# Near corrections of 156 queries for each 32 keys, and a far switch in the middle of a key tile

**Trace summary.** How to read it: one execution, slowest core, us unless ns; L and a number is a source line. 1 busy time by engine, 2 the same in 40 slices (tenths; PEclk the granted TensorE clock), 3 DMA queues, 4 the chain that set the end, 5 groups by cost and what they waited for, 6 DMA issues and landing times. The chain is left out here.

```text
span 1606.3 us, 34915 instructions
## 1 busy us (share of the span) xinstructions
PE 1405.1 (87%) x13104; PEld 944.9 (59%) x13104; DVE 1131.9 (70%) x2645; ACT 877.2 (55%) x1252; POOL 438.7 (27%) x419
## 2 busy tenths in 40 slices
PE   2875579999998999999999996699999999999565
PEld 1664134443443434444444434699999999999454
DVE  3555889888898989999999920366666666666367
ACT  2322037766676767777777774355555555555311
POOL 7541317777634353000000000011111111111254
PEclk8888569999999999999999998799999999999777
DMA  3573554345466654332133004655555555555498
GB/s 107 192 205 128 144 159 70 75 82 98 94 156 182 205 146 81 49 49 36 24 42 49 5 9 156 246 151 152 157 158 156 151 153 151 154 158 159 118 255 226
DMA packets 191231, 204.18 MB, mean 127 GB/s; under 512 B 83614, under 2 KB 165408, under 8 KB 188898
## 3 DMA queue, kind: packets, MB, share of 16 engines
q1 hardware_dynamic: 174386, 131.22, 34.9%
q0 software_dynamic: 15968, 59.12, 11.1%
q10 hardware_dynamic: 720, 11.67, 1.8%
HBM read 137.54 MB, written 64.14 MB: 126 GB/s over the span
## 5 line engine op out<-in xcount | busy, mean ns | idle before, releaser
L898 ACT ACTIVATE probs<-sc 128x1024 f32<-128x1024 f32 x512 | 523.3, 1025 | 227.9 <-PE sc L814 174.0
L930 DVE CUSTOM_DVE_ANT_0 biased<-sm,bias_qk 128x512 bf16<-128x512 f32 x640 | 415.9, 688 | 52.2 <-PE sm L773 43.3
L1071 PE MATMUL gu<-w_all,x_hi 128*128 x1136 | 292.6, 330 | 2.9 <-DVE x_lo L1175 2.9
L1048 POOL DMA_INDIRECT y_dram<-ys,row_of x71 | 68.4, 963 | 818.5 <-ACT ys L1147 818.5
L800 PE MATMUL sc<-stack 64*128 64x512 f32 x1024 | 258.5, 501 | 13.7 <-DMA stack<-maxT 13.2
L773 PE MATMUL sm<-stack 62*128 62x512 f32 x1024 | 235.4, 456 | 38.6 <-DVE rowmax L930 19.5
L933 DVE TENSOR_REDUCE rowmax<-sm 128x1 f32<-128x512 f32 x384 | 247.3, 686 | 13.1 <-PE sm L773 4.5
L800 PEld LDWEIGHTS sc<-stack 64*128 64x128 f32 x1024 | 96.0, 184 | 223.1 <-issue 189.1
L1071 PEld LDWEIGHTS gu<-w_all,x_hi 128*128 128x128 f32 x1136 | 202.1, 190 | 3.7 <-issue 3.5
L1071 PE MATMUL gu<-w_all,x_lo 128*128 x568 | 184.3, 324 | 0.0
L1188 DVE TENSOR_TENSOR h_lo<-ht,h_hi 128x384 fp32r<-128x384 f32 x142 | 72.6, 552 | 156.6 <-ACT h_hi L1140 156.6
(11 more groups left out here) (169 smaller groups left out, 1867.1 us busy)
## 6 DMA issues: line engine op xcount, KB each, us to landing
wd_raw<-w_dn_in SPq DMA_DIRECT2D x142, 384.0 KB, 3.9
stack<-qk_dram SPq DMA_DIRECT2D x192, 128.0 KB, 6.1
qk_dram<-w_gu SPq DMA_DIRECT2D x32, 512.0 KB, 3.0
w_raw<-w_gu_in POOLq DMA_DIRECT2D x8, 1408.0 KB, 7.3
w_split<-w_all POOLq DMA_DIRECT2D x4, 2816.0 KB, 10.4
w_all<-w_split ACTq DMA_DIRECT2D x4, 2816.0 KB, 20.2
xs_dram<-w_gu POOLq DMA_DIRECT2D x18, 512.0 KB, 3.3
xs<-xs_dram SPq DMA_DIRECT2D x71, 128.0 KB, 3.3
```

What stands on the lines that cost most here:

```text
L898: nc.scalar.activation(probs[:, step % 2, 2 * hp:2 * hp + 2, :], sc[:, 2 * hp:2 * hp + 2, :], ACT.Exp, scale=1.0 / SCALE_INV).then_inc(sem ...
L930: nc.vector.tensor_tensor_reduce(biased[:, slot], sm[:, slot, :], bias_qk[:, at:at + HALF], 1.0, LOWEST, ALU.add, ALU.max, to).then_inc(se ...
L1071: last = nc.tensor.matmul(gu[:, 2 * j + which, 0:IC], x[:, k, :], w_all[:, bass.ds(e * (2 * GK) + at, IC)], start=(i == 0), stop=(i == 3 * ...
```

**Starting point.**

| what | value |
|---|---|
| profiled execution | 1609.01 us, span 1606.3 us |
| TensorE busy over the span | 1405.1 us, 87% |
| VectorE busy over the span | 1131.9 us, 70% |
| ScalarE busy over the span | 877.2 us, 55% |
| GpSimd busy over the span | 438.7 us, 27% |
| 500 to 700 us (attention): TensorE, VectorE, ScalarE busy | 189.87, 176.18, 137.45 us of 200 |
| 500 to 700 us: granted TensorE clock | 0.98 |
| 20 to 60 us (projection): TensorE, GpSimd busy | 24.67, 27.64 us of 40 |
| L219 fill of v_tail with ones, at 7.73 us: busy | 3.76 us |
| L814 near corrections: matmuls, busy, mean of one | 2560, 112.8 us, 254 ns |
| L930 maxima with bias table | 640, 415.9 us, 688 ns |

**Reference program.**

```python
xn = _layernorm(x)
Q, K, V = (xn @ W.T + b for each), split into 16 heads of 16
scores = einsum('bhqd,bhkd->bhqk', Q, K) / sqrt(16)
pos = jnp.arange(T)[None, :] - jnp.arange(T)[:, None]
idx = jnp.clip(pos + 125 // 2, 0, 124)
scores = scores + sigmoid(et_gate) * time_bias[:, :, idx] + is_gate
context = softmax(scores) @ V
out = x + context @ Wo.T + bo + experts(xn)     # router softmax, top 2 of 8, silu(gate) * up, down
```

**Patch.** The near correction of a group of 32 keys covers its own 156 queries, from 62 before its first key to 62 past its last, where before all four groups of a key tile covered the same 252 queries; where such a window is empty its matmul is not issued (2304 instead of 2560 in all). At key tile 0 every group still begins at query 0. The far rows now switch from one end of the bias to the other at the middle of a key tile. The bias row is therefore made relative to both ends (two rows of 450, four later operations on 900 elements), and the table for the maxima is spread by six transfers from rows of 900 values, with a second small table for key tile 0 of the maxima. The table of near corrections is loaded by nine transfers in place of three. The bias buffers are carved out of v_tail, so the fill of v_tail with ones moves from the start of GpSimd's program to a place ahead of the normalisation of chunk 3, and VectorE waits for it at chunk 4. The number of maxima with a bias table and the work of VectorE and ScalarE in attention stay as they are.

```diff
--- before.py
+++ after.py
@@ -71,10 +71,13 @@
 TBLEN = 448
 TBW = TBLEN + 2
 
-BQ = 2 * T - P
-BQ_NEAR = T - P - REACH
-BQ_W = 2 * P + REACH
-FAR_FROM = P - REACH
+BQ_FROM = 3 * P
+BQ = 3 * HALF - BQ_FROM
+BQ_NEAR = T - P - BQ_FROM - REACH
+BQ_W = P + 2 * REACH
+SWITCH = P // 2
+NEAR_Q = 32 + 2 * REACH
+NEAR_W = P + 2 * REACH
 STACK = 2 * 2 * T
 CONSTS = ["anti", "tri", "iota8", "steps", "tile_after", "token_rows"]
 
@@ -118,9 +121,12 @@
         wvr = carve([KT, D + E], FP32)
         parts = carve([PSLOTS, 2, HALF], FP32R)
         masks = mem["masks"] = carve([2, T], FP32)
-        bias = carve([TBW], FP32)[0:2]
-        bias32 = carve([TBW], FP32)[0:2]
-        bias_parts = carve([3 * TBW // 2], FP32)[0:2].bitcast(BF16).rearrange("p (c t) -> p c t", c=3)
+        carve_bias = carver(mem["v_tail"], 0)
+        bias = carve_bias([TBW], FP32)[0:2]
+
+        bias32 = carve_bias([2, TBW], FP32)[0:2]
+        rest = carve_bias([2, TBW], FP32)[0:2]
+        bias_parts = carve_bias([3 * TBW], FP32)[0:2].bitcast(BF16).rearrange("p (c e t) -> p c e t", c=3, e=2)
         xhi, xlo = (mem["stacks"][2][:, w].rearrange("p h (s k t) -> p s (h k) t", s=2, k=KT // 2) for w in range(2))
         wqk_hi = sb("wqk_hi", [P, KT, 2 * D], FP32R)
         wqk_lo = sb("wqk_lo", [P, KT, 2 * D], FP32R)
@@ -215,34 +221,49 @@
             for side, at in enumerate((0, TBLEN - 1)):
                 pool.dma_start(bias[:, TBLEN + side:TBLEN + side + 1],
                                io["time_bias"][0:1, at:at + 1].partition_broadcast(2)).then_inc(sem["bias_loaded"], 16)
-            for tile in (mem["v_head"], mem["v_tail"]):
-                nc.gpsimd.memset(tile[:], 1.0).then_inc(sem["ones_ready"], 1)
+            nc.gpsimd.memset(mem["v_head"][:], 1.0).then_inc(sem["ones_ready"], 1)
             normalise(0)
             link, _ = linker(pool, sem["bias_chain"])
             pool.wait_ge(sem["bias_loaded"], 48)
             pool.wait_ge(sem["gates_loaded"], 32)
             pool.wait_ge(sem["sig_ready"], 3)
             link(nc.gpsimd.tensor_scalar(bias[:], bias[:], sig[:, 2:3], gates[:, 1:2], ALU.mult, ALU.add))
-            link(nc.gpsimd.tensor_scalar(bias32[:], bias[:], bias[:, TBLEN:TBLEN + 1], SCALE_INV, ALU.subtract, ALU.mult))
-            pool.dma_start(mem["bias32_dram"], bias32[0:1, :]).then_inc(sem["bias32_stored"], 16)
+            for end in range(2):
+                link(nc.gpsimd.tensor_scalar(bias32[:, end], bias[:], bias[:, TBLEN + end:TBLEN + end + 1], SCALE_INV,
+                                             ALU.subtract, ALU.mult))
+            pool.dma_start(mem["bias32_dram"], bias32[0:1]).then_inc(sem["bias32_stored"], 16)
             link(nc.gpsimd.tensor_copy(bias_parts[:, 0], bias32[:]))
-            link(nc.gpsimd.tensor_tensor(bias[:], bias32[:], bias_parts[:, 0], ALU.subtract))
-            link(nc.gpsimd.tensor_copy(bias_parts[:, 1], bias[:]))
-            link(nc.gpsimd.tensor_tensor(bias_parts[:, 2], bias[:], bias_parts[:, 1], ALU.subtract))
-            pool.dma_start(mem["bias_dram"].rearrange("c s t -> s c t"), bias_parts[:]).then_inc(sem["bias_stored"], 16)
+            link(nc.gpsimd.tensor_tensor(rest[:], bias32[:], bias_parts[:, 0], ALU.subtract))
+            link(nc.gpsimd.tensor_copy(bias_parts[:, 1], rest[:]))
+            link(nc.gpsimd.tensor_tensor(bias_parts[:, 2], rest[:], bias_parts[:, 1], ALU.subtract))
+            pool.dma_start(mem["bias_dram"].rearrange("c s e t -> s c e t"), bias_parts[:]).then_inc(sem["bias_stored"], 16)
             normalise(1)
             rise = mem["bias32_dram"]
             pool.wait_ge(sem["bias32_stored"], 16)
             pool.dma_start(rise_end[:], bass.AP(rise.tensor, rise.offset + TBLEN + 1, [[0, P], [1, 1]]))\
                 .then_inc(sem["end_spread"], 16)
-            pool.dma_start(mem["bias_rows"], bass.AP(rise.tensor, rise.offset, [[0, P], [1, TBW]]))\
+            pool.dma_start(mem["bias_rows"], bass.AP(rise.tensor, rise.offset, [[0, P], [1, 2 * TBW]]))\
                 .then_inc(sem["bias_rows_set"], 16)
             link(nc.gpsimd.memset(mem["bias_qk"][:], 0.0))
+            link(nc.gpsimd.memset(mem["bias_q0"][:], 0.0))
             pool.wait_ge(sem["bias_rows_set"], 16)
             rows = mem["bias_rows"]
-            pool.dma_start(mem["bias_qk"][:, BQ_NEAR:BQ_NEAR + BQ_W],
-                           bass.AP(rows.tensor, rows.offset + P + 1, [[TBW - 1, P], [1, BQ_W]]))\
-                .then_inc(sem["bias_spread"], 16)
+
+            def spread(table, at, queries, first, last, end):
+
+                start = queries.start * (2 * TBW - 1) + P + 1 + first + end * TBW
+                pool.dma_start(table[queries, at + first:at + last],
+                               bass.AP(rows.tensor, rows.offset + start,
+                                       [[2 * TBW - 1, queries.stop - queries.start], [1, last - first]]))\
+                    .then_inc(sem["bias_spread"], 16)
+
+            every = slice(0, P)
+            spread(mem["bias_qk"], BQ_NEAR, every, 0, REACH, 0)
+            spread(mem["bias_qk"], BQ_NEAR, slice(SWITCH, P), REACH, REACH + P, 0)
+            spread(mem["bias_qk"], BQ_NEAR, slice(0, SWITCH), REACH, REACH + P, 1)
+            spread(mem["bias_qk"], BQ_NEAR, every, REACH + P, BQ_W, 1)
+            spread(mem["bias_q0"], -REACH, every, REACH, REACH + P, 0)
+            spread(mem["bias_q0"], -REACH, every, REACH + P, BQ_W, 1)
             pool.wait_ge(sem["end_spread"], 16)
             pool.wait_ge(sem["masks_loaded"], 32)
             link(nc.gpsimd.tensor_copy(rise_split[:, 0:1], rise_end[:]))
@@ -251,8 +272,9 @@
             link(nc.gpsimd.tensor_tensor(rise_pick[:, 2:3], rise_pick[:, 0:1], rise_pick[:, 1:2], ALU.add))
             normalise(2)
             fixed_rows(nc, mem, sem, 0)
-            pool.wait_ge(sem["bias_spread"], 16)
-            nc.gpsimd.memset(mem["bias_qk"][0:FAR_FROM, BQ_NEAR + P + REACH:BQ_NEAR + BQ_W], 0.0)
+            pool.wait_ge(sem["bias_spread"], 16 * 6)
+            pool.wait_ge(sem["bias_stored"], 16)
+            nc.gpsimd.memset(mem["v_tail"][:], 1.0).then_inc(sem["ones_ready"], 1)
             for c in range(3, NC):
                 normalise(c)
                 if c == 4:
...
@@ -460,8 +484,11 @@
     loads = []
     for j in range(3):
         rows = slice(32 * j, 32 * j + 32)
-        fall = parts.offset + (2 * j + 1) * TBW
-        loads.append((mem["near"][rows], bass.AP(parts.tensor, fall + 96, [[1, 32], [-32, 4], [1, 256]])))
+        for at, first, last, end in ((0, 0, REACH + SWITCH, 1), (0, REACH + SWITCH, NEAR_W, 0),
+                                     (NEAR_W - REACH, REACH, NEAR_W, 0)):
+            fall = parts.offset + ((2 * j + 1) * 2 + end) * TBW
+            loads.append((mem["near"][rows, :, at + first:at + last],
+                          bass.AP(parts.tensor, fall + 96 + first, [[1, 32], [-32, 4], [1, last - first]])))
     return loads
 
 
@@ -616,10 +643,15 @@
 
 
 
-def near_queries(i, half):
-
-    lo, hi = max(P * i - REACH, HALF * half), min(P * i + P + REACH, HALF * half + HALF)
-    return lo - HALF * half, hi - lo, lo - (P * i - REACH)
+def near_queries(i, half, g):
+
+    first = P * i - REACH
+    lo, hi = max(first + 32 * g if i else 0, HALF * half), min(first + 32 * g + NEAR_Q, HALF * half + HALF)
+    return lo - HALF * half, hi - lo, lo - first + (0 if i else NEAR_W - REACH)
+
+
+def is_near(i, half):
+    return any(near_queries(i, half, g)[1] > 0 for g in range(4))
 
 
 def load_tile(mem, sem, queue, t):
...
@@ -794,23 +826,25 @@
...
             def near_scores(step, hp):
 
                 half, i = step // QT, step % QT
-                at, width, col = near_queries(i, half)
-                if width <= 0:
+                if not is_near(i, half):
                     return
                 for h in (2 * hp, 2 * hp + 1):
                     for g in range(4):
+                        at, width, col = near_queries(i, half, g)
+                        if width <= 0:
+                            continue
                         last = nc.tensor.matmul(sc[32 * g:32 * g + 32, h, at:at + width], anti[0:96, :],
                                                 near[0:96, g, col:col + width], start=False, stop=True,
                                                 skip_group_check=True)
@@ -926,8 +960,9 @@
                 dve.wait_ge(sem["max_scores"], taken[0])
                 to = rowmax[:, u % 2, s, hp, j, half:half + 1]
                 if max_near(j, half):
-                    at = T - P - P * j + HALF * half
-                    nc.vector.tensor_tensor_reduce(biased[:, slot], sm[:, slot, :], bias_qk[:, at:at + HALF], 1.0,
+                    at = T - P - P * j + HALF * half - BQ_FROM
+                    table = bias_qk[:, at:at + HALF] if j else mem["bias_q0"][:]
+                    nc.vector.tensor_tensor_reduce(biased[:, slot], sm[:, slot, :], table, 1.0,
```

(20 more changed lines are left out.)

**Forecast.** The prediction took TensorE to bound attention: 20 us saved there, less 9 us lost in the projection behind GpSimd's table work, made 11 us less. It forecast 1598 us, range 1587 to 1609.

**Effect.** Faster: a run takes 0.92% less time than it did.

The kernel after the change takes 1590.69 us (median of six runs, 1588.7 to 1595.56) against 1609.89 us for the kernel before (six runs, 1604.11 to 1613.05). The ratio of the two is 0.9908, with a 95% interval of 0.9883 to 0.9932. The profiled execution took 1589.89 us, span 1587.1 us. The range of 1587 to 1609 us holds the time, and the gain is larger than the 11 us forecast.

What follows compares the result with a forecast made beforehand.

Steps and rivals of the forecast that it cites:

- save 20 us in attention: Attention: 1.4 us a unit, 22 us over 16 units, taken as 20 us from TensorE's shorter near corrections.
- cost 9 us in the projection: Projection: GpSimd's longer table work and the moved fill delay the chunks by about 9 us, lasting to its end.
- the sum of 1.4 us a unit: Attention, TensorE: savings of 0.65 us on 252-column corrections, 0.35 on clipped ones and 0.4 on 62-column ones.
- durations by width: Attention, TensorE: four side-by-side corrections take about 95 ns plus 0.42 ns per column; 252 columns 200 ns, 156 about 160.
- the 120 ns for four: Attention, TensorE: time read for four 62-column corrections side by side; dropping half the matmuls was to save 0.4 us a unit.
- VectorE's ring of three score banks: Attention: if it holds the step time, 3 us won, 9 lost, 1616 us; chance of slower 0.09.
- steps that are closer to VectorE's pace: Attention steps without a near correction; for them the 22 us saving was taken as 20 us.
- the fill's old place was hidden behind the first statistics: Start of the projection: moving the 3.76 us fill of v_tail away from there gives nothing back.
- the slack of 0.6: Projection: the third chunk's normalisation had only 0.60 us of slack against about 2.5 us of added transfer and table work.
- divided 500 us of attention by 48.1 us: Attention: 500 us read as about 10.4 of the 16 units, 48.1 us each, with TensorE setting the pace.

**Why the prediction came out as it did.**

The prediction had the direction right and the time in its range, in part by luck. It said that narrower corrections would save 20 us in attention, where TensorE sets the pace, and that longer table work on GpSimd would cost 9 us in the projection, 11 us less in all. Measured were 19.2 us less by the medians and 14.8 us by the ratio 0.9908 (10.9 to 18.8), and 10.3 us (5.9 to 14.4) when the two kernels were compared once more.

The main cause that belongs to the change is TensorE's shorter near corrections, as predicted, but they are worth about 9 us and not 20. With them alone put into the kernel before (which then leaves out part of the corrections), it was 9.1 us faster (ratio 0.9943, 0.9912 to 0.9974), and a unit of attention that nothing disturbs fell from 46.55 to 45.98 us, 0.57 us or 9.1 us over 16 units, in every kernel that had them. In the profiled pair attention took 757.5 us before and 736.4 us after, 21.1 us less, and the larger part of this is something else: less waiting at the starts of units 1 to 8. Their excess over the quiet pace was 22.2 us before and 9.5 us after, 12.7 us less. Where the excess comes from is shown: with GpSimd's zeroing, scattering and weight preparation put off until attention is over, it is 0.4 us in the kernel before and 1.3 us in the changed one. Its size is not a fixed property of the changed kernel, whose second profile had 27.2 us and took 1607.11 us instead of 1589.89.

**The gain per unit.** The step that failed is the sum of 1.4 us a unit, which took the busy time of the corrections for time that goes away with them. In the quiet units of the two kernels with GpSimd's work postponed (units 4 to 11, means), TensorE took this long from the start of a block of maxima to the start of the next scores: 1.292 us before and 1.226 after where the corrections had 252 columns, 1.041 and 1.017 where they were clipped to 190, 0.964 and 0.960 where they had 62, and 1.017 and 1.014 where there were none. With eight, eight and four such blocks in a unit, the 252-column corrections give 0.5 us (0.65 forecast), the clipped ones 0.2 us (0.35 forecast) and the 62-column ones 0.01 us (0.4 forecast), although half of the matmuls of the last are gone. At 252 columns the durations by width were a fair guide: a block of eight corrections held the value matmuls back 0.226 us before and 0.146 us after in the median, 40 ns for each four. At 62 columns the reading was wrong: the 120 ns for four was busy time, most of which ran beside the matmuls around it. TensorE's timeline at such a step, before (two matmuls of maxima, eight corrections, the value matmuls, the next scores):

```profile
723.03 0.39 PE L773 MATMUL sm<-stack 62*128 62x512 f32 x2
723.35 0.24 PE L814 MATMUL sc<-near,anti 96*32 96x62 bf16 x8
723.42 0.61 PE L830 MATMUL pv<-probs,v_tail 128*32 128x256 f32 x8
723.96 0.50 PE L800 MATMUL sc<-stack 64*128 64x512 f32 x2
```

and after, with four corrections in place of eight:

```profile
710.20 0.39 PE L805 MATMUL sm<-stack 62*128 62x512 f32 x2
710.52 0.20 PE L848 MATMUL sc<-near,anti 96*32 96x62 bf16 x2
710.54 0.41 PE L864 MATMUL pv<-probs,v_tail 128*32 128x256 f32 x2
710.55 0.19 PE L848 MATMUL sc<-near,anti 96*32 96x62 bf16 x2
710.58 0.60 PE L864 MATMUL pv<-probs,v_tail 128*32 128x256 f32 x6
711.11 0.50 PE L832 MATMUL sc<-stack 64*128 64x512 f32 x2
```

From the maxima to the next scores it is 0.93 us before and 0.91 us after: the value matmuls began 0.07 us behind the first of a block of corrections that was busy for 0.24 us.

**The ring of VectorE.** The prediction named VectorE's ring of three score banks, should it hold the step time, as the strongest way to a slower kernel, and took off 2 us for steps that are closer to VectorE's pace. It took about 3 us. TensorE's waits for the row maxima over attention, with GpSimd's work postponed, before and after (total us, times, longest us):

```profile
PE sm L774 <- DVE rowmax L934: 4.3, 15, 0.3
```

```profile
PE sm L806 <- DVE rowmax L969: 7.5, 30, 0.7
```

These 3.2 us are 0.20 us a unit, about a quarter of the 0.77 us that TensorE would have gained without them. A timeline of the changed kernel shows such a wait of 0.17 us ahead of the maxima in a step with a correction:

```profile
704.03 0.51 PE L832 MATMUL sc<-stack 64*128 64x512 f32 x2
704.71 0.50 PE L805 MATMUL sm<-stack 62*128 62x512 f32 x2 [0.17 <-DVE rowmax L968]
705.14 0.32 PE L848 MATMUL sc<-near,anti 96*32 96x156 bf16 x8
```

**The projection.** The mechanism was right: a second subtraction, doubled operations, six transfers and the fill delay the normalisations, and the delay stays. The step that failed is the sentence that the fill's old place was hidden behind the first statistics, which put its gain at nothing. It was not hidden: VectorE's four-element tensor_scalar lasted 4.98 us, until the fill ended, and with the fill alone moved it lasted 1.42 us and the second to fourth chunk came 4.2 to 4.9 us sooner. The forecast cost of GpSimd's longer work was near: from the first operation of the bias chain on, the second chunk's normalisation came 4.2 us later in the changed kernel (5 forecast), the third another 3.4 us (1.9 forecast, 2.5 less the slack of 0.6) and the fourth another 1.2 us (1.4 forecast), 8.8 us together, where the forecast's terms add up to 8.3 and it took 9. But the chain itself began 3.8 us sooner, and 5.0 us were left at the fourth chunk's normalisation, 4.5 us at the first exponential. Behind the fourth chunk the size of the cost stays open. The first exponential of the kernel before, at 222.6 us, is itself late: two other kernels with the same projection (the one with narrow corrections alone, and the one before with GpSimd's work postponed) had it at 217.5 and 217.0 us, and four profiles with the changed projection at 226.1 to 227.5, so single profiles put the cost anywhere from 3.5 to 10.5 us. By the whole kernel's time, the changed kernel with 252 queries for every group again was 2.9 us slower than the kernel before (from 1.4 us faster to 7.2 slower). In the Trainium skill, the page "SBUF — State Buffer", section "Who interferes with whom", says that a tensor_scalar can take the port pair that VectorE shares with GpSimd and is then fully blocked while GpSimd's instruction holds it, while an operation with two SBUF inputs contends only with GpSimd instructions that read SBUF. The trace agrees on both: the tensor_scalar, whose record begins at 6.54 us during the first of two back-to-back fills, ended with the second, and the tensor_tensor at 6.27 us took 0.17 us beside the first.

**What the prediction did not see.** It divided 500 us of attention by 48.1 us and took this for TensorE's pace. The quiet pace is 46.55 us; the rest was TensorE waiting for four tiny transfers of maxima (13.2 us over attention) and running at the 1.2 GHz level behind such waits (for 13.7 us). That the excess fell with the change in the first profile gave the profiled attention the 20 us that was forecast, for another reason; this is the luck. With everything of the change but the narrow windows the excess was 22.0 us, so the shifted start of attention does not remove it. Whether narrower corrections shorten it on average stays open: the three profiles with narrow corrections and GpSimd's work beside attention have 9.5, 13.4 and 27.2 us, the three with wide ones 21.5 to 22.2 us. The two comparisons of the changed kernel, 14.8 and 10.3 us faster by their ratios, both lie above what the corrections' 9.1 us and the projection's cost leave (4.6 us with 4.5 for the projection, 6.2 with 2.9), but the 9.1 and the 2.9 have intervals of 5 and 4 us to either side, which cover the difference of the second. The stages behind attention add to the profiled gain as well, 2.6 us (623.5 against 626.1 us from the last exponential's start to the end); the other kernels with the full overlap have 623.3 to 624.6 us there, and no run shows a cause.

**What to carry to other kernels.**

Before dividing a stage's time by its repetitions, list the length of each repetition: the quiet ones give the pace that a saving on the busiest engine can move, and the excess of the others has a cause of its own. Busy time of small matmuls that run side by side with their neighbours is not time that goes away with them; take the distance between the starts of the blocks around them. When an instruction of a few elements lasts microseconds, look at what ends together with it on another engine before calling that work hidden.

**What the runs showed of the hardware.**

- A wait of TensorE for data costs twice when the clock falls behind it. After a wait of 3.57 us at the start of unit 6 in the kernel before, the granted clock was 0.58 for the next 4 us, and eight value matmuls took 1.07 us in place of 0.61; after a wait of 2.37 us in the changed kernel it stayed at 1.00. In the Trainium skill, the page "TensorE: Matmul & The Clock Gate", section "HAM oscillation — how this bites in real kernels", tells of a kernel whose matmuls start cold behind each wait for a DMA. The traces agree for the 3.57 us wait and for one of 5.38 us (granted clock 0.56 from 520 to 526 us, behind it); behind the 2.37 us wait no matmul started cold.
- A long instruction on GpSimd can hold a tiny one on VectorE: an operation on 128x4 elements lasted 4.98 us beside two fills in a row and 1.38 us beside one.
- Four transfers of maxima, 8 KB each, landed late beside GpSimd's work with its large transfers: TensorE's waits for them over attention were 13.2 us with that work and 0.5 us without.
- The same projection takes different times. Up to the fourth chunk's normalisation the kernel before and the one with narrow corrections alone agree (63.20 and 63.93 us), but the first exponential comes at 222.6 and 217.5 us. From 60 to 120 us the granted clock was 0.86 in the first and 0.97 in the second; it was 0.87 to 0.88 in the four profiles with the changed projection. So part of the cost that single profiles give the longer tables may be the clock's; no run separates the two.
